# Corrections of a Householder column on TensorE: x spread over the weights' columns in place of row form and broadcast product, at all numbers of blocks

## The chip, the cores and the metric

One NeuronCore of a Trainium2 chip runs the whole program. The metric is the device time of one execution in microseconds (us). The engines are named as in the profile: PE (TensorE matmuls) and PEld (its weight loads), DVE (VectorE), ACT (ScalarE), POOL (GpSimd), SP (SyncE).

## What is computed

The reference normalises the graph matrix `adj` (512 x 512, symmetric), takes the eigenvectors U of that Laplacian, applies a two-layer graph network in this basis to x (16 x 512 x 128, after layer normalisation), and then a layer of eight experts with routing. What matters here is the cut of the first part:

```python
L_norm = d_inv_sqrt[:, None] * L * d_inv_sqrt[None, :]
_, U = jnp.linalg.eigh(L_norm)
agg = jnp.einsum('mn,bnd->bmd', U.T, features)
h = jax.nn.relu(agg @ W1 + b1)
out = h @ W2 + b2
return jnp.einsum('nm,bmd->bnd', U, out)
```

There is no eigensolver on the chip, so the kernel writes one out: Householder reduction of the matrix to tridiagonal form, eigenvalues of that form, its eigenvectors, and the transform back. The change lies in the first of these steps, the function `tridiagonalise`.

## The kernel before

**The work of `tridiagonalise`.** It eliminates 511 columns one after another (`for k in range(COLUMNS)`, the same loop written once for each engine). Column k has a Householder vector x, a norm and from it the scalars s and tau, and a vector w; the matrix should then be updated by v w' + w v'. That update is held back for a panel of `NB_PANEL` = 32 columns: the pairs (v, w) of a panel are kept in `VW`, and at the end of a panel (`end_of_panel` on PE, `update` on DVE, L289 and L489) they are applied to A in one go. Inside a panel a product with the current matrix is therefore the product with the old A plus corrections by the pairs held back. t = k mod 32 is their number in pairs, n = 2t the number of their columns in `WV`. A column with t = 0 has no corrections.

**Blocks.** Rows and columns of A are in blocks of 128. `shape_of(k)` gives w0, the first block still alive, W = 4 - w0, the number of blocks left, and p, the pivot's place in its block. W is 4 for the first 127 columns, then 3, 2 and 1 for 128 each. `parts_of(w0)` divides the columns of A that are left into two parts if W is over 2, and leaves them in one otherwise. With four blocks both parts have 256 columns; with three the first has 128 and the second 256.

**One column, in order.** DVE writes x (L574, `x_ready`). PE then makes the rows of x'A block by block: for each block i a product with 32 columns of weights whose output goes to partitions 32i to 32i+31 (L327), part by part, and between the parts or behind them the sum for the norm (L315). ACT copies each part out of PSUM into `rows` (L402). On DVE `vectors_of(k-1)` finishes the pair before: v into `VW` (L479), m1 = s*a_col + y (L482), then with a scalar of ACT m2 and w (L485, L486, `w_ready`). Then DVE makes the scalars from root and norm (L528 to L533, `scalars_ready`).

**The corrections.** PE waits for w and for ACT's copies, makes x'WV in row form, W products with 32 columns of weights (L338, into a bank of `prow`, which is free only after ACT's copy), and ACT copies it to `zr` (L410). ACT has put the pivot's row of WV into the other half of `zr` (L406). One product with a broadcast selector as weights (L347) then adds up the blocks and spreads both over all partitions: `zz`. DVE multiplies V by `zz` into `C` (L540) and sums C along its last axis (L544) to the corrections of y and of the pivot column, `ya`. The rows of A come back to column form as `pcol`, one product a block with `rows` as weights (L350). With W over 2 DVE adds pcol to the sum (L550). With W of 1 or 2 ACT copies pcol into `C` ahead of the sum (L415), so that the sum has it in.

**The end of a column.** DVE makes x'y (L560). ACT makes sa from the pivot column (L419, `a_pivot_in`), DVE puts both in `mvd` (L562, `dots_in`), PE sums over the partitions (L355), DVE makes the factor op (L571) and from it, from tau*x (`xtm`, ACT, L421 to L424) and from r*y (`rym`, DVE, L564, with a tiny nudge at the next pivot, L568) the next x (L574). ACT also makes es, c0 and c1 (L412, L416, L426) and stores v (L371).

**What sets the order.** Nothing is planned by a program: each engine runs its own list in order, and semaphores order the engines among each other. A wait holds up everything behind it on its engine. On PE, `keep_clock` (L282) puts products of zeros, 512 columns each, into three places of a column: two behind the rows if W is at most 2, four behind pcol, three behind the dots. POOL works on another step alongside (the smallest eigenproblem), and SP has nothing to do here. The lines on which the order of PE rests:

```python
if n:
    if W <= 2:
        keep_clock(FILL_ROWS)
    pe.wait_ge(S["rows_copied"], parts_before[k] + len(parts) - 1)
    pe.wait_ge(S["w_ready"], k)
    for i in range(W):
        last = mm(zrow[len(parts) - 1][32 * i:32 * i + 32, 0:n], x[:, w0 + i, :], WVn[:, w0 + i, :],
                  start=True, stop=True)
```

## Time and profile before

| | |
|---|---|
| median of three runs | 5074.14 us (5070.9 to 5097.83) |
| the profiled execution, its own time | 5064.1 us |
| its span, first to last instruction | 5062.3 us |
| mean granted clock of PE, as a share of full speed | 0.853 |
| busy share of the span: PE, PEld, DVE, ACT, POOL | 70, 35, 74, 50, 29% |
| reduction to tridiagonal form | 54 to 2852 us |

A timeline row gives start and duration in us, the engine, the source line, the operation, and output and inputs by the program's names; x8 at its end says that eight instructions are merged in it. Brackets give idle time ahead of it and what ended it. A product in fp32 shows as two passes, so four products are x8. Starts of PE's passes are recorded, their ends are modelled.

### The profile page before, as it was taken

What the parts mean: (1) busy time and instruction counts of PE and PEld (TensorE: products, weight loads), DVE (VectorE), ACT (ScalarE), POOL (GpSimd) and SP (SyncE); (2) the same over time, 40 slices, a digit from 0 to 9 for tenths busy, and PEclk for the clock granted to TensorE, in tenths of its full rate; (3) what the DMA queues carried; (4) which work ended last, traced back from release to release, by engine and by line L of the source; (5) the groups of instructions that cost most, each with busy time, mean ns of one, the idle gap of its engine ahead of it and who ended that gap; (6) DMA issues with size and microseconds to landing.
All of it is one profiled execution on the core that took longest, in us unless ns stands there. A gap on an engine that the chain in (4) does not pass through costs nothing. (4 is left out here: it accounts for less than half of the span.)

```text
span 5062.3 us, 79789 instructions
## 1 busy us (share of the span) xinstructions
PE 3537.9 (70%) x20204; PEld 1778.7 (35%) x20204; DVE 3726.9 (74%) x17126; ACT 2507.2 (50%) x9471; POOL 1451.3 (29%) x4927
## 2 busy tenths in 40 slices
PE   7899999889988888878877434323240004999999
PEld 4455454444443433333333211101130002445554
DVE  6777787777777777776777788888888895545444
ACT  4666566666666666665666564666630000122121
POOL 0777777777777777000000000000000000000000
PEclk9999899999989999998899766666675557999999
DMA  0000000000000000000000000000000002000000
GB/s 9 2 2 2 1 2 2 1 1 2 1 1 1 1 1 1 1 1 1 1 1 1 1 0 1 0 0 0 0 1 0 0 0 54 0 5 9 7 7 9
DMA packets 17669, 16.81 MB, mean 3 GB/s; under 512 B 1880, under 2 KB 14560, under 8 KB 17248
## 3 DMA queue, kind: packets, MB, share of 16 engines
q1 hardware_dynamic: 17248, 12.02, 0.9%
q8 instruction: 163, 2.67, 0.2%
q14 instruction: 258, 2.11, 0.1%
HBM read 7.83 MB, written 4.19 MB: 2 GB/s over the span
## 5 line engine op out<-in xcount | busy, mean ns | idle before, releaser
L282 PE MATMUL h_trailing<-h_zeros 128*128 128x512 bf16 x4118 | 1169.7, 398 | 0.0
L282 PEld LDWEIGHTS h_trailing<-h_zeros 128*128 128x128 bf16 x4118 | 431.2, 126 | 204.6 <-issue 33.9
L847 PE MATMUL ev_pairs<-ev_sgn,ev_ident_bf 128*128 128x480 bf16 x256 | 125.6, 491 | 538.5 <-ACT ev_sgn L814 538.5
L1133 POOL TENSOR_SCALAR vec_upper<-colnum,rownum 128x128 f32<-128x128 f32 x1 | 0.6, 616 | 1701.8 <-SPq L1000 1701.8
L1603 PE MATMUL ffn_pE<-fWd,ffn_hT 128*128 128x512 f32 x1024 | 487.4, 630 | 0.8 <-ACT ffn_hT L1660 0.8
L327 PE MATMUL h_prow<-A,h_vp 128*32 128x256 f32 (+1 forms) x4336 | 449.2, 382 | 33.6 <-DVE A L499 11.0
L350 PE MATMUL h_dve_bank<-h_sel,h_rows 128*128 128x1 f32 x2552 | 390.1, 250 | 4.7 <-ACT h_rows L402 4.6
L697 POOL TENSOR_TENSOR leaf_qi<-leaf_q,leaf_minus 1x2 f32<-1x2 f32 x540 | 376.8, 698 | 42.2
L880 DVE SCALAR_TENSOR_TENSOR ev_H<-ev_H,ev_ne2s,ev_t 128x120 f32<-128x120 f32 x992 | 341.2, 344 | 35.4
L350 PEld LDWEIGHTS h_dve_bank<-h_sel,h_rows 128*128 128x128 f32 x2552 | 353.7, 195 | 24.0 <-issue 10.1
L802 ACT ACTIVATE ev_H<-ev_shift,ev_dk 128x120 f32<-128x120 f32 x1024 | 302.1, 384 | 59.4 <-DVEq L870 59.4
L402 ACT COPY h_rows<-h_prow 128x256 f32<-128x256 f32 (+3 forms) x766 | 252.8, 330 | 154.7 <-PE h_prow L327 152.3
L355 PE MATMUL h_dve_bank<-h_mvd,ones 128*128 128x3 f32 x1022 | 198.1, 264 | 187.3 <-DVEq L563 183.7
L879 DVE TENSOR_TENSOR ev_t<-ev_H 128x120 f32<-128x120 f32 x1024 | 289.4, 283 | 51.3 <-ACT ev_H L802 10.1
L355 PEld LDWEIGHTS h_dve_bank<-h_mvd,ones 128*128 128x128 f32 x1022 | 164.8, 198 | 433.1 <-DVEq L563 430.3
L1337 PE MATMUL bt_big<-ident,YT 128*128 128x128 f32 x16 | 3.6, 423 | 444.3 <-PEq L1742 444.3
L1603 PEld LDWEIGHTS ffn_pE<-fWd,ffn_hT 128*128 128x128 f32 x1024 | 203.3, 203 | 244.8 <-issue 242.7
L412 ACT ACTIVATE h_sc<-h_half_ident,scales 128x1 f32<-128x1 f32 x511 | 150.5, 295 | 272.6 <-DVEq L534 271.3
L347 PE MATMUL h_z_bank<-h_zr,h_sel_pivot 128*128 128x4 f32 (+30 forms) x990 | 205.6, 289 | 109.9 <-ACT h_zr L410 97.7
L419 ACT ACTIVATE h_sa<-h_ya,h_sc 128x1 f32<-128x1 f32 x511 | 150.5, 294 | 251.1 <-DVE h_ya L544 249.6
L814 ACT ACTIVATE ev_sgn<-ev_H,ev_tiny 128x3960 bf16<-128x3960 f32 (+2 forms) x40 | 118.2, 2954 | 249.8 <-DVEq L895 241.7
L847 PEld LDWEIGHTS ev_pairs<-ev_sgn,ev_ident_bf 128*128 128x128 bf16 x256 | 31.3, 122 | 598.1 <-ACT ev_sgn L814 558.7
(505 smaller groups left out, 8166.7 us busy)
## 6 DMA issues: line engine op xcount, KB each, us to landing
out_y<-X SPq DMA_DIRECT2D x16, 256.0 KB, 2.3
fWd<-in_L_ffn_Wd SPq DMA_DIRECT2D x8, 256.0 KB
A<-in_adj SPq DMA_DIRECT2D x1, 1024.0 KB, 5.2
fW<-in_L_ffn_W SPq DMA_DIRECT2D x1, 256.0 KB
gW<-in_L_gnn_W SPq DMA_DIRECT2D x2, 64.0 KB
X<-in_x SPq DMA_DIRECT2D x4, 0.5 KB, 9.9
gb<-in_L_gnn_b SPq DMA_DIRECT2D x1, 64.0 KB
gb<-in_L_gnn_b SPq DMA_DIRECT2D x1, 0.5 KB
```

Source lines behind the costliest of these rows:

```text
L282: nc.tensor.matmul(spare[:, 0:n], zeros[:, 0:P], zeros[:, 0:n], start=True, stop=True)
L327: last = mm(prow[32 * i:32 * i + 32, part, lo:hi], x[:, w0 + i, :], A[:, w0 + i, lo:hi], start=True, stop=True)
L347: mm(zz[:, :, 0:n], sel_pivot[:, W - 1, p:p + 1].broadcast_to([P, P]), zr[:, :, 0:n], start=True, stop=True).then_inc(S["z_ready"], 1)
L350: last = mm(pcol[:, c:c + 1], rows[:, c * P:(c + 1) * P], sel[:, W - 1:W], start=True, stop=True)
L355: mm(pd, ones[:], mvd[:], start=True, stop=True).then_inc(S["dots_ready"], 1)
L402: copy(rows[0:32 * W, lo:hi], prow[0:32 * W, part, lo:hi]).then_inc(S["rows_copied"], 1)
L697: then(tt(qi[:, i, :], q[:, i, :], Lf.minus[:], ALU.pow))
L802: last = nc.scalar.activation(H[:, r + 1, :], flat(shift[:]), ACT.Identity, bias=dk[:, r:r + 1], scale=-1.0)
L847: nc.tensor.matmul(out, ident_bf[:], rows(at + 1), start=True, stop=False)
L879: c.then(v.tensor_tensor(t[:], H[:, i + 1, :], H[:, i, :], ALU.mult))
L880: c.then(v.scalar_tensor_tensor(H[:, i + 1, :], prev, ne2s[:, i:i + 1], t[:], ALU.mult, ALU.add))
L1603: last = nc.tensor.matmul(pE[:, c % 2, h, :], hT[:, t % 2, j, c * P:(c + 1) * P], G.fWd[:, j, h * N:(h + 1) * N], start=(j == 0), stop=(j ...
```

## The change

The corrections are made without row form. x of a block, one column wide, is read with stride zero as the whole 128 x 128 weights, so that the product with WV gives the block's sum on all 128 partitions at once; the W blocks accumulate in PSUM (`zz[:, 0]`). The pivot's row comes from one more product with a column of the identity, spread in the same way (`zz[:, 1]`). The name `direct` is set to True for every column, so the branches with `not direct` are never taken, and L338, L347, L406 and L410 have no counterpart that runs. `corrections` is defined and not called.

The new function `corrections_everywhere` waits for w. With two parts it stands between two halves of the second part's rows on PE; with one part it stands behind pcol. The zero products behind the rows stay where there is one part. Along with it, m1 moves on DVE from `vectors_of` to the column that it belongs to: behind x'y if W is at most 2, behind `rym` otherwise. The nudge moves from DVE to ACT, with semaphores `rym_ready` and `nudged`, and `xtm_ready` is counted up by the instructions themselves (`xtm_before`). On ACT, v is stored earlier, pcol is copied ahead of es if W is at most 2, and c1 is made ahead of the wait for the pivot column if W is over 2 and at the end otherwise. The diff leaves out the list of semaphore names and two lines that only follow from the rest:

```diff
@@ -269,6 +269,9 @@
         z_before = [0]
         for k in range(COLUMNS):
             z_before.append(z_before[-1] + (1 if k % nb else 0))
+        xtm_before = [0]
+        for k in range(COLUMNS):
+            xtm_before.append(xtm_before[-1] + min(shape_of(k)[1], 2))
         adds_before = {}
         adds = 0
         for k in panels:
...
@@ -308,11 +311,28 @@
                 w0, W, p = shape_of(k)
                 n = 2 * (k % nb)
                 parts = parts_of(w0)
+                direct = True
                 WVn = WV[:, :, 0:n]
 
                 def norm():
                     pe.wait_ge(S["norm_in"], k + 1)
                     mm(nrm, ones[:], mvn[:], start=True, stop=True).then_inc(S["norm_ready"], 1)
+
+                def corrections():
+                    pe.wait_ge(S["rows_copied"], parts_before[k] + len(parts) - 1)
+                    pe.wait_ge(S["w_ready"], k)
+                    for i in range(W):
+                        last = mm(zrow[len(parts) - 1][32 * i:32 * i + 32, 0:n], x[:, w0 + i, :], WVn[:, w0 + i, :],
+                                  start=True, stop=True)
+                    last.then_inc(S["zrow_ready"], 1)
+
+                def corrections_everywhere():
+                    pe.wait_ge(S["w_ready"], k)
+                    for i in range(W):
+                        mm(zz[:, 0, 0:n], x[:, w0 + i, 0:1].broadcast_to([P, P]), WVn[:, w0 + i, :],
+                           start=(i == 0), stop=(i == W - 1))
+                    mm(zz[:, 1, 0:n], ident[:, p:p + 1].broadcast_to([P, P]), WVn[:, w0, :],
+                       start=True, stop=True).then_inc(S["z_ready"], 1)
 
                 pe.wait_ge(S["x_ready"], k + 1)
                 if n == 0:
...
@@ -323,33 +343,34 @@
                 for part, (lo, hi) in enumerate(parts):
                     if n == 0 and k:
                         pe.wait_ge(S["A_updated"], adds_before[k - 1] + part + 1)
-                    for i in range(W):
-                        last = mm(prow[32 * i:32 * i + 32, part, lo:hi], x[:, w0 + i, :], A[:, w0 + i, lo:hi],
-                                  start=True, stop=True)
+                    halves = [(lo, hi)]
+                    if n and part:
+                        halves = [(lo, (lo + hi) // 2), ((lo + hi) // 2, hi)]
+                    for half, (first, end) in enumerate(halves):
+                        if half:
+                            corrections_everywhere()
+                        for i in range(W):
+                            last = mm(prow[32 * i:32 * i + 32, part, first:end], x[:, w0 + i, :],
+                                      A[:, w0 + i, first:end], start=True, stop=True)
                     last.then_inc(S["rows_ready"], 1)
                     if n and part == 0:
                         norm()
-                if n:
-                    if W <= 2:
-                        keep_clock(FILL_ROWS)
-                    pe.wait_ge(S["rows_copied"], parts_before[k] + len(parts) - 1)
-                    pe.wait_ge(S["w_ready"], k)
-                    for i in range(W):
-                        last = mm(zrow[len(parts) - 1][32 * i:32 * i + 32, 0:n], x[:, w0 + i, :], WVn[:, w0 + i, :],
-                                  start=True, stop=True)
-                    last.then_inc(S["zrow_ready"], 1)
+                if n and len(parts) == 1:
+                    keep_clock(FILL_ROWS)
+                if n and not direct:
+                    pe.wait_ge(S["zrow_copied"], z_before[k] + 1)
+                    mm(zz[:, :, 0:n], sel_pivot[:, W - 1, p:p + 1].broadcast_to([P, P]), zr[:, :, 0:n],
+                       start=True, stop=True).then_inc(S["z_ready"], 1)
                 if k:
                     pe.wait_ge(S["dots_taken"], k)
                 for part, (lo, hi) in enumerate(parts):
                     pe.wait_ge(S["rows_copied"], parts_before[k] + part + 1)
-                    if n and part == len(parts) - 1:
-                        pe.wait_ge(S["zrow_copied"], z_before[k] + 1)
-                        mm(zz[:, :, 0:n], sel_pivot[:, W - 1, p:p + 1].broadcast_to([P, P]), zr[:, :, 0:n],
-                           start=True, stop=True).then_inc(S["z_ready"], 1)
                     for c in range(lo // P, hi // P):
                         last = mm(pcol[:, c:c + 1], rows[:, c * P:(c + 1) * P], sel[:, W - 1:W],
                                   start=True, stop=True)
                 last.then_inc(S["pcol_ready"], 1)
+                if n and len(parts) == 1:
+                    corrections_everywhere()
                 keep_clock(FILL_DOTS)
                 pe.wait_ge(S["dots_in"], k + 1)
                 mm(pd, ones[:], mvd[:], start=True, stop=True).then_inc(S["dots_ready"], 1)
...
@@ -397,36 +419,50 @@
                             act.wait_ge(S["transposed"], 2 * ended(k - 1) + 2)
                             copy(panelT[0:2 * nb, 1, w0 * P:N],
                                  prow[0:2 * nb, 1, w0 * P:N]).then_inc(S["transposes_copied"], 1)
+                def corrections_copied():
+                    act.wait_ge(S["zrow_ready"], z_before[k] + 1)
+                    o.settle()
+                    copy(zr[0:32 * W, 0, 0:n], zrow[len(parts) - 1][0:32 * W, 0:n]).then_inc(S["zrow_copied"], 1)
+
                 for part, (lo, hi) in enumerate(parts):
+                    if n and not direct and part:
+                        corrections_copied()
                     act.wait_ge(S["rows_ready"], parts_before[k] + part + 1)
                     copy(rows[0:32 * W, lo:hi], prow[0:32 * W, part, lo:hi]).then_inc(S["rows_copied"], 1)
                     if n and part == 0:
                         square_root()
-                        act.wait_ge(S["w_ready"], k)
-                        o.plain(line(zr[:, 1, 0:n], WV[:, w0, 0:n], ACT.Identity, scale=ident[:, p:p + 1]))
-                if n:
-                    act.wait_ge(S["zrow_ready"], z_before[k] + 1)
-                    o.settle()
-                    copy(zr[0:32 * W, 0, 0:n], zrow[len(parts) - 1][0:32 * W, 0:n]).then_inc(S["zrow_copied"], 1)
-                act.wait_ge(S["scalars_ready"], k + 1)
-                o.plain(line(es, half_ident[:, p:p + 1], ACT.Identity, scale=G.s_b[:, k:k + 1]))
+                        if not direct:
+                            act.wait_ge(S["w_ready"], k)
+                            o.plain(line(zr[:, 1, 0:n], WV[:, w0, 0:n], ACT.Identity, scale=ident[:, p:p + 1]))
                 if n and W <= 2:
                     act.wait_ge(S["pcol_ready"], k + 1)
                     copy(C[:, 0, w0:NC, 0], pcol[:, w0:NC]).then_inc(S["pcol_copied"], 1)
+                if k and W <= 2:
+                    v_stored(k - 1)
+                act.wait_ge(S["scalars_ready"], k + 1)
+                o.plain(line(es, half_ident[:, p:p + 1], ACT.Identity, scale=G.s_b[:, k:k + 1]))
                 o.plain(line(c0, G.tau_b[:, k:k + 1], ACT.Identity, scale=0.5))
+                if W > 2:
+                    o.plain(line(c1, G.tau_b[:, k:k + 1], ACT.Identity, scale=G.s_b[:, k:k + 1]))
+                    if k:
+                        v_stored(k - 1)
                 o.settle()
                 act.wait_ge(S["a_col_ready"], k + 1)
                 line(sa[:, 1:2], a_col[:, w0:w0 + 1], ACT.Identity, scale=es).then_inc(S["a_pivot_in"], 1)
                 x = vp[:, k % 2, :, 0]
-                o.then(line(masked_tau, below[:, p, 0:1], ACT.Identity, scale=G.tau_b[:, k:k + 1]))
+                masked = o.plain(line(masked_tau, below[:, p, 0:1], ACT.Identity, scale=G.tau_b[:, k:k + 1]))
                 if W > 1:
-                    o.plain(line(xtm[:, w0 + 1:NC], x[:, w0 + 1:NC], ACT.Identity, scale=G.tau_b[:, k:k + 1]))
-                o.then(line(xtm[:, w0:w0 + 1], x[:, w0:w0 + 1], ACT.Identity, scale=masked_tau))
-                act.sem_inc(S["xtm_ready"], 1)
-                o.plain(line(c1, G.tau_b[:, k:k + 1], ACT.Identity, scale=G.s_b[:, k:k + 1]))
-                if k:
-                    v_stored(k - 1)
-                o.settle()
+                    line(xtm[:, w0 + 1:NC], x[:, w0 + 1:NC], ACT.Identity,
+                         scale=G.tau_b[:, k:k + 1]).then_inc(S["xtm_ready"], 1)
+                o.upto(masked)
+                line(xtm[:, w0:w0 + 1], x[:, w0:w0 + 1], ACT.Identity, scale=masked_tau).then_inc(S["xtm_ready"], 1)
+                if k + 1 < COLUMNS:
+                    w1, _, p1 = shape_of(k + 1)
+                    nudged = rym[:, w1:w1 + 1]
+                    act.wait_ge(S["rym_ready"], k + 1)
+                    line(nudged, ident[:, p1:p1 + 1], ACT.Identity, scale=-NUDGE, bias=nudged).then_inc(S["nudged"], 1)
+                if W <= 2:
+                    o.then(line(c1, G.tau_b[:, k:k + 1], ACT.Identity, scale=G.s_b[:, k:k + 1]))
             scalars_of_w(COLUMNS - 1)
             v_stored(COLUMNS - 1)
 
...
@@ -468,7 +504,7 @@
             dve.wait_ge(S["x_ready"], 1)
             dve.sem_inc(S["setup"], 1)
 
-            def vectors_of(k, y):
+            def vectors_of(k):
                 w0, W, p = shape_of(k)
                 t = k % nb
                 blocks = slice(w0, NC)
...
@@ -479,7 +515,6 @@
                 o.plain(stt(flat[:, blocks, 2 * t:2 * t + 2 * nb + 2:2 * nb + 1],
                             pivot[:, p, 0:W].unsqueeze(2).broadcast_to(pair), s,
                             vp[:, k % 2, blocks, 0].unsqueeze(2).broadcast_to(pair), ALU.mult, ALU.add))
-                o.plain(stt(m1[:, blocks], a_col[:, blocks], s, y[:, blocks], ALU.mult, ALU.add))
                 o.settle()
                 dve.wait_ge(S["dots_taken"], k + 1)
                 o.then(stt(m2[:, blocks], VW[:, blocks, 0, 2 * t], hh, m1[:, blocks], ALU.mult, ALU.subtract))
...
@@ -558,24 +593,25 @@
                     o.then(dv.tensor_copy(y[:, blocks], pcol[:, blocks]))
                     dve.wait_ge(S["a_col_ready"], k + 1)
                 o.plain(stt(junk[:, 1, blocks], x, 1.0, y[:, blocks], ALU.mult, ALU.mult, accum_out=mvd[:, 0:1]))
+                if W <= 2:
+                    o.plain(stt(m1[:, blocks], a_col[:, blocks], s, y[:, blocks], ALU.mult, ALU.add))
                 dve.wait_ge(S["a_pivot_in"], k + 1)
                 o.then(stt(mvd[:, 1:3], y[:, w0:w0 + 1].broadcast_to([P, 2]), first, sa[:], ALU.mult, ALU.add))
                 dve.sem_inc(S["dots_in"], 1)
-                o.then(stt(rym[:, blocks], y[:, blocks], r, below[:, p, 0:W], ALU.mult, ALU.mult))
-                if k + 1 < COLUMNS:
-                    w1, _, p1 = shape_of(k + 1)
-                    nudged = rym[:, w1:w1 + 1]
-                    o.plain(stt(nudged, ident[:, p1:p1 + 1], -NUDGE, nudged, ALU.mult, ALU.add))
+                stt(rym[:, blocks], y[:, blocks], r, below[:, p, 0:W], ALU.mult, ALU.mult).then_inc(S["rym_ready"], 1)
+                if W > 2:
+                    o.plain(stt(m1[:, blocks], a_col[:, blocks], s, y[:, blocks], ALU.mult, ALU.add))
                 o.settle()
                 dve.wait_ge(S["dots_ready"], k + 1)
                 ts(op, pd[:, 0:1], r, pd[:, 1:2], ALU.mult, ALU.add).then_inc(S["dots_read"], 1)
                 dve.wait_ge(S["dots_read"], k + 1)
-                dve.wait_ge(S["xtm_ready"], k + 1)
+                dve.wait_ge(S["xtm_ready"], xtm_before[k] + min(W, 2))
+                dve.wait_ge(S["nudged"] if k + 1 < COLUMNS else S["rym_ready"], k + 1)
                 stt(x_next, xtm[:, blocks], op, rym[:, blocks], ALU.mult, ALU.subtract).then_inc(S["x_ready"], 1)
                 dve.wait_ge(S["x_ready"], k + 2)
             o.settle()
             o.restart()
-            vectors_of(COLUMNS - 1, y)
+            vectors_of(COLUMNS - 1)
             dve.wait_ge(S["a_col_ready"], COLUMNS)
             o.settle()
             o.restart()
```

## Rows read from the trace of the kernel before

**Rows 1.** Windows by stage: us; busy PE, PEld, DVE, ACT, POOL; clock; DMA share, GB/s.

```profile
54.00:776.00 722.00, 658.14 (x5699) 361.90 (x5697) 565.73 (x2926) 469.95 (x2012) 490.08 (x1680) 0.96 0.01 2
776.00:1490.00 714.00, 641.66 (x4766) 348.95 (x4765) 544.73 (x2968) 458.62 (x2040) 544.73 (x1841) 0.92 0.01 1
1490.00:2188.00 698.00, 579.83 (x3470) 274.73 (x3470) 510.15 (x2828) 465.71 (x2042) 407.81 (x1387) 0.98 0.00 1
2188.00:2852.00 664.00, 533.08 (x2692) 248.75 (x2690) 476.84 (x2820) 415.32 (x1913) 0.00 (x0) 0.94 0.00 1
```

**Rows 2.** Timeline of DVE, one column, four blocks: start, duration (us), engine, line, shapes.

```profile
310.96 0.23 DVE L574 SCALAR_TENSOR_TENSOR h_vp<-h_xtm,h_sc,h_rym 128x4 f32<-128x4 f32 x1
...
311.77 0.21 DVE L482 SCALAR_TENSOR_TENSOR h_m<-h_ya,scales,h_yw 128x4 f32<-128x4 f32 x1
...
312.27 0.24 DVE L486 TENSOR_SCALAR h_VW<-h_m,inverses 128x8 f32<-128x8 f32 x1
...
313.88 0.42 DVE L540 TENSOR_TENSOR h_C<-h_VW,h_z_bank 128x256 f32<-128x256 f32 x1 [0.15 <-PE h_z_bank L347]
314.34 0.43 DVE L544 TENSOR_REDUCE h_ya<-h_C 128x8 f32<-128x264 f32 x1
314.80 0.16 DVE L550 TENSOR_TENSOR h_yw<-h_dve_bank,h_ya 128x4 f32<-128x4 f32 x1
...
315.19 0.22 DVE L562 SCALAR_TENSOR_TENSOR h_mvd<-h_yw,ident,h_sa 128x2 f32<-128x2 f32 x1
...
316.01 0.28 DVE L571 TENSOR_SCALAR h_sc<-h_dve_bank,inverses 128x1 f32<-128x1 f32 x1
316.33 0.23 DVE L574 SCALAR_TENSOR_TENSOR h_vp<-h_xtm,h_sc,h_rym 128x4 f32<-128x4 f32 x1
```

**Rows 3.** Timeline of PE's matmuls, the same column.

```profile
313.44 0.41 PE L347 MATMUL h_z_bank<-h_zr,h_sel_pivot 128*128 128x64 f32 x2
313.68 0.56 PE L350 MATMUL h_dve_bank<-h_sel,h_rows 128*128 128x1 f32 x4
314.10 1.02 PE L282 MATMUL h_trailing<-h_zeros 128*128 128x512 bf16 x4
315.52 0.39 PE L355 MATMUL h_dve_bank<-h_mvd,ones 128*128 128x3 f32 x2 [0.40 <-DVEq L563]
```

**Rows 4.** Timeline of PE's weight loads, the same column.

```profile
311.81 0.30 PEld L315 LDWEIGHTS h_norm_bank<-h_mvn,ones 128*128 128x128 f32 x2 [0.41 <-DVEq L522]
312.12 0.16 PEld L327 LDWEIGHTS h_prow<-A,h_vp 128*32 128x32 f32 x8
312.62 0.19 PEld L338 LDWEIGHTS h_prow<-h_VW,h_vp 128*32 128x32 f32 x8 [0.34 <-ACT h_rows L402]
312.85 0.52 PEld L350 LDWEIGHTS h_dve_bank<-h_sel,h_rows 128*128 128x128 f32 x4
```

**Rows 5.** Timeline of ACT, the same column: the copy of the second part.

```profile
312.83 0.37 ACT L402 COPY h_rows<-h_prow 128x256 f32<-128x256 f32 x1
```

**Rows 6.** Timeline of DVE, column with t = 2, four blocks.

```profile
239.25 0.23 DVE L574 SCALAR_TENSOR_TENSOR h_vp<-h_xtm,h_sc,h_rym 128x4 f32<-128x4 f32 x1
...
243.00 0.22 DVE L562 SCALAR_TENSOR_TENSOR h_mvd<-h_yw,ident,h_sa 128x2 f32<-128x2 f32 x1
```

**Rows 7.** Timeline of DVE, column with t = 16, three blocks.

```profile
1044.80 0.22 DVE L574 SCALAR_TENSOR_TENSOR h_vp<-h_xtm,h_sc,h_rym 128x3 f32<-128x3 f32 x1
...
1048.78 0.22 DVE L562 SCALAR_TENSOR_TENSOR h_mvd<-h_yw,ident,h_sa 128x2 f32<-128x2 f32 x1
```

**Rows 8.** Groups by line: busy us, mean ns | idle before; two blocks, then one.

```profile
L544 DVE TENSOR_REDUCE h_ya<-h_C 128x4 f32<-128x252 f32 (+30 forms) x124 | 36.1, 291 | 28.4 <-ACT h_C L415 27.6
...
L544 DVE TENSOR_REDUCE h_ya<-h_C 128x2 f32<-128x126 f32 (+30 forms) x124 | 27.8, 224 | 24.5 <-ACT h_C L415 20.6
L540 DVE TENSOR_TENSOR h_C<-h_VW,h_z_bank 128x124 f32<-128x124 f32 (+30 forms) x124 | 27.5, 222 | 23.9 <-PE h_z_bank L347 12.5
```

**Rows 9.** Window of L574 alone: us, DVE busy (count), clock, DMA share, GB/s.

```profile
2363.00:2403.00 40.00, 1.32 (x6) 0.50 0.00 1
```

More of the change, by code:

```diff
@@ L256, in tridiagonalise @@
                  "norm_ready", "root_ready", "scalars_ready", "rows_ready", "rows_copied", "zrow_ready",
-                 "zrow_copied", "z_ready", "pcol_ready", "pcol_copied", "xtm_ready", "a_col_ready", "a_pivot_in", "dots_in", "dots_ready", "dots_read", "dots_taken", "w_ready",
+                 "zrow_copied", "z_ready", "pcol_ready", "pcol_copied", "xtm_ready", "a_col_ready", "a_pivot_in", "rym_ready", "nudged", "dots_in", "dots_ready", "dots_read", "dots_taken", "w_ready",
                  "transposed", "transposes_copied", "updates_ready", "A_updated", "leaf_order")
@@ L378, in _ @@
                 parts = parts_of(w0)
+                direct = True
                 if n == 0:
@@ L525, in _ @@
                         o.plain(dv.memset(zr[:, 0, :], 0.0))
-                    vectors_of(k - 1, y)
+                    vectors_of(k - 1)
                 dve.wait_ge(S["root_ready"], k + 1)
```

## The prediction, made before the changed kernel was run

> **What bounds the kernel now.** I read the table of stages first: the reduction to tridiagonal form takes the stretch from 54 to 2852 us, four windows by the number W of 128-column blocks left: 722 us for four blocks, 714 for three, 698 for two, 664 for one [rows 1]. Everything the change touches runs there, and no engine is full in it (vector engine 566 of 722 us, tensor matmuls 658, much of that zero matmuls that fill gaps). It is a loop of 511 dependent columns, so what counts is the chain inside one column, and I read the timelines of single columns, counting from the moment x is ready (end of L574). An example is the 17th column of a panel (t = 16, where t is the number of vector pairs held back) with four blocks: x ready at 311.19, next x at 316.56, so 5.37 us [rows 2].
>
> In that column w is ready at 1.32 us (end of L486). The tensor engine then makes the corrections in row form, ACT copies them, the broadcast product L347 ends at 313.85, and the vector engine multiplies (L540) at 2.69 and sums (L544) until 3.58. L550, which adds the row sums of A to it, starts at 3.61, right behind the sum [rows 2, 3]. The other input of L550 is the second batch of L350, whose four passes are over at 314.24, that is 3.05 [rows 3]. **So pcol has about half a microsecond of slack**, because A's rows for both parts go through the tensor engine before w is even ready. From L562 (4.00) to the next x there is a fixed tail of 1.37 us [rows 2].
>
> **The price of a pass.** All of this is fp32, and one product shows as two passes. With narrow 128x32 weights eight passes load within 0.16 to 0.19 us, since different blocks go to different columns of the array. With full 128x128 weights two loads take 0.30 and four 0.52 us: 0.11 us from one to the next, each 0.19 long [rows 4]. The change turns W narrow products plus one full one into W+1 full ones: 10 passes instead of 8 narrow and 2 full ones with four blocks, 8 with three, 6 with two, 4 with one. The moving side is at most 62 columns and hides under the load, as it does in L350 with one column.
>
> A rule speaks against even that price. The Trainium skill, page "TensorE: Matmul & The Clock Gate", section "Part 3: Packing small matmuls — row/col tiling", says that a weight load overlaps a running matmul only if it goes to another row group. By it full-height loads would stand one behind another, 0.19 us each. The rows of L350 show 0.11, so the trace doesn't agree, and the sum doesn't use it.
>
> **Four blocks, step by step** (us after x).
> - The multiply-add L482 leaves the path to w: 0.21 long, 0.09 of it under its predecessor, so w is ready 0.13 earlier, at 1.19. The root and the scalar chain wait for the norm, and that stays where it is.
> - First half of the second part's rows: narrow, 128 columns, before w is there; free.
> - The wait for w now stands in the middle of the rows on the tensor queue. L338's first load comes 0.11 after w [rows 2, 4], so the first correction loads at 1.31, the tenth at 1.31 + 9 x 0.11 = 2.30, and the result is ready at 2.63. L540 could start at 2.66; the vector engine itself is not there before 2.68. Gain here: 0.01 to 0.03.
> - Behind the corrections the second half of the rows is queued. From L315's second load to L327's first are 0.20 us [rows 4]: they start at 2.50. I allow 0.43 for the two passes over 128 columns, as L347 takes 0.41 for 64 [rows 3], so they end at 2.93. Before, ACT could start its copy of them at 1.64 [rows 5].
> - ACT copies the part (hand-over 0.06, between the 0.03 from L347's end to L540 and the 0.10 below; duration 0.37 [rows 2, 3, 5]): ends 3.36. On ACT es, c0, c1 and the store of v come behind it, and sa would be done by 4.3 to 4.35, just in time.
> - Four L350 passes: load at 3.41, end at 4.03. A wait of the vector engine on the tensor engine costs 0.10 (L355 ends 315.91, L571 starts 316.01 [rows 2, 3]): L550 at 4.13 instead of 3.61. L562 needs 0.29 behind it (then bound by the vector engine, no longer by sa): **4.42 instead of 4.00**.
> - The zero matmuls behind L350 (four, 0.21 us apart [rows 3]) end at 4.74, when the dots are wanted at 4.75: no further delay, with no reserve.
> - Tail: the nudge goes to ACT, which gets rym at L562 + 0.6, and is done 0.2 before L574 wants it; m1 takes its place on the vector engine under the wait for the dots. Both free; if the cover went, 0.2 at most.
>
> So L562 is at 4.42 whatever t is. Before, it moves with t because L540 and L544 do: 3.52 at t = 2 [rows 6], 4.00 at t = 16, 0.034 per column, and reaches 4.42 at t of 28. The loss falls from 0.9 to nothing: (28 x 0.9 / 2) / 31 = 0.41 per column, by 123 columns with corrections = **+50 us**.
>
> **Three blocks.** Two passes fewer (0.22), a copy 0.02 shorter, a slightly shorter start: L562 at about 4.15. Before 3.76 at t = 16 [rows 7], and the scalar chain gains about 0.1 in the last columns. Mean 0.37, by 124 columns: **+46 us**.
>
> **Two and one block.** Here the rows are one part, and the change moves pcol ahead of the corrections, so ACT's copy into C is long done when the sum wants it. L544's idle time released by L415 is 27.6 and 20.6 us [rows 8], less about 0.04 for 124 ordinary hand-overs (5 us): 22.6 and 15.6. The corrections (six or four full passes) would be ready at about 2.55 and 1.9 us, before the vector engine reaches L540 at 2.6 to 2.7: hidden. With one block L540's 12.5 us of waiting for z [rows 8] mostly goes, and L528 moves up by 0.09; I take 9 us for both. Bounds: nothing and 12.5 + 11. Together **-23 and -25 us**. m1 goes under the wait for sa (0.2), free. Fifteen panel ends: w 0.13 earlier, -2 us.
>
> **Sum:** 50 + 46 - 23 - 25 - 2 = +46 us. Against the profiled execution (5064.1, span 5062.3) that is 5110; the median of the three runs, 5074.14, is 10 above it, and on that scale the forecast is **5120 us**.
>
> **Rivals.**
> 1. *The passes hide and the kernel is faster.* Should full loads of a one-column broadcast cost about as little as narrow ones (0.01 instead of 0.11), or should the second half of the rows get ahead of the corrections, pcol would be ready by about 3.2 and never decide. It decides from the point where pcol comes before L544's end, 3.58 at t = 16. Then four blocks gain 0.02, three 0.1 to 0.15: -2 - 15 - 48 - 2 = -67, or 5007 us. For it: L347 already loads a broadcast column. Against it: that load costs the same as any full one [rows 4]. Chance 0.11.
> 2. *The granted clock comes back.* The mean granted clock is 0.96, 0.92, 0.98 and 0.94 in the four windows [rows 1], which with levels of 1.2 and 2.4 GHz makes 58 + 114 + 28 + 80 = 280 us at 1.2. In a stretch of 40 us at a granted clock of 0.50, six columns fit, 6.7 us each [rows 9], against 5.2 in the mean of 664 us by 128 columns: by that share, 62 us are lost to the low level. The new gaps of the tensor engine with three and four blocks are smaller (some 0.6 us a column instead of 1.1), so 20 to 45 us may return: 5075 to 5100, within no change or just above. Chance 0.17.
> 3. *The clock is lost with one and two blocks.* There the tensor engine waits some 1.0 us for the dots instead of 0.6. If eighty more columns ran at the low level, at 6.7 instead of 5.2 us, that is +120 us: 5240. The point from which it decides is some thirty such columns. Chance 0.05.
> 4. *Loads one after another,* 0.19 instead of 0.11: +0.8 in 123 columns, +0.65 in 124, and with two blocks the corrections would come after L540: 5375 us or so. This is what the skill's page on TensorE would give. Chance 0.02, as rows 4 speak against it.
>
> **How the numbers follow.** The forecast itself has 0.65; its unknowns (start of the second half +-0.1, the hand-over 0.04 or 0.10, gains with two and one block from 25 to 71) make +-25 us: 5095 to 5150. The range reaches to rival 2 and a little way towards 3: 5070 to 5165. A measurement can tell about 0.5%, 25 us, from no change: above 5099.5 is slower, below 5048.8 faster. Faster is rival 1 (0.11) and a remainder (0.02): 0.13. Same is most of rival 2 and the low edge of the forecast: 0.19. The rest, 0.68, is slower.
>
> **What the changed profile would show.** With four blocks, ten full loads about 0.11 apart from 1.3 to 2.3 us; ACT's second copy near 3.0 instead of 1.65; L550's counterpart released by the tensor engine and not by the sum; columns of 5.8 us whatever t is (5.5 with three blocks), where they now run from 4.9 to 5.9. With one and two blocks, no idle time before the sum released by the copy into C, and columns 0.2 shorter. I am wrong if L550 still follows the sum at once, if the passes are 0.05 or 0.19 apart, or if the dots start late behind zero matmuls.

## The result: slower, through a clock that the forecast had the other way round

The changed kernel takes 5497.66 us (median of four, 5462.85 to 5506.76) against 5072.52: 1.0796 times the time before, with a 95% interval of 1.0744 to 1.0848. The forecast was 5120, in a range from 5070 to 5165. The profiled execution took 5462.85 us, its span is 5461.1, and the mean granted clock fell from 0.853 to 0.782. What comes after the reduction takes the same time as before, 2211 us against 2210.

The windows by number of blocks, as in [rows 1] (us; busy PE, PEld, DVE, ACT, POOL; granted clock; DMA share, GB/s):

```profile
54.00:1012.00 958.00, 928.10 (x6563) 584.46 (x6687) 537.32 (x2800) 423.32 (x1892) 628.69 (x2166) 0.74 0.00 1
1012.00:1945.00 933.00, 893.05 (x5421) 546.17 (x5502) 524.09 (x2838) 422.83 (x1920) 708.89 (x2433) 0.69 0.00 1
1945.00:2612.00 667.00, 566.11 (x3406) 307.70 (x3468) 489.56 (x2698) 415.33 (x1921) 89.25 (x309) 0.99 0.00 1
2612.00:3250.00 638.00, 504.48 (x2642) 278.24 (x2692) 462.40 (x2695) 390.63 (x1793) 0.00 (x0) 0.93 0.00 1
```

Four blocks take 958 us instead of 722 and three 933 instead of 714; two take 667 instead of 698, one 638 instead of 664. So +455 and -57 us. The last two are the forecast's -23 and -25 to within 10 us. The first two were to be +96, and their clock is the news: 0.74 and 0.69, where it had been 0.96 and 0.92. With levels of 1.2 and 2.4 GHz that is 498 and 578 us at the lower one, against 58 and 114.

**A column at the high level.** First PE's matmuls in the 27th column of a panel (t = 26, four blocks, x ready at 496.33), then DVE:

```profile
497.62 1.09 PE L332 MATMUL h_z_bank<-h_VW,h_vp 128*128 128x52 f32 x8
498.55 0.39 PE L334 MATMUL h_z_bank<-h_VW,ident 128*128 128x52 f32 x2
498.87 0.43 PE L353 MATMUL h_prow<-A,h_vp 128*32 128x128 f32 x8
499.22 1.17 PE L369 MATMUL h_dve_bank<-h_sel,h_rows 128*128 128x1 f32 x8
```

```profile
497.28 0.23 DVE L521 TENSOR_SCALAR h_VW<-h_m,inverses 128x8 f32<-128x8 f32 x1
...
499.63 0.59 DVE L579 TENSOR_REDUCE h_ya<-h_C 128x8 f32<-128x424 f32 x1
500.50 0.16 DVE L585 TENSOR_TENSOR h_yw<-h_dve_bank,h_ya 128x4 f32<-128x4 f32 x1 [0.27 <-PE h_dve_bank L369]
...
500.78 0.22 DVE L599 SCALAR_TENSOR_TENSOR h_mvd<-h_yw,ident,h_sa 128x2 f32<-128x2 f32 x1
...
501.93 0.23 DVE L610 SCALAR_TENSOR_TENSOR h_vp<-h_xtm,h_sc,h_rym 128x4 f32<-128x4 f32 x1
```

Counted from x: w 1.18 (forecast 1.19), ten passes from 1.29, the second half of the rows at 2.54 (2.50), the eight pcol passes over at 4.06 (4.03), L585, which was L550, at 4.17 (4.13), L599, which was L562, at 4.45 (4.42). The column is 5.82 us, as forecast (5.8). Compare [rows 2, 3]: L585 no longer follows the sum, whose end is 500.22; it waits for pcol. Over the whole stretch that wait is 108.9 us (group by line; busy and mean ns | idle before and its releaser):

```profile
L585 DVE TENSOR_TENSOR h_yw<-h_dve_bank,h_ya 128x4 f32<-128x4 f32 x123 | 20.0, 162 | 109.8 <-PE h_dve_bank L369 108.9
```

**A column at the low level.** PE in a column with t = 5, x ready at 89.04, and then both columns as windows:

```profile
91.72 1.88 PE L332 MATMUL h_z_bank<-h_VW,h_vp 128*128 128x10 f32 x8
93.45 0.58 PE L334 MATMUL h_z_bank<-h_VW,ident 128*128 128x10 f32 x2
93.96 0.65 PE L353 MATMUL h_prow<-A,h_vp 128*32 128x128 f32 x8
94.54 1.87 PE L369 MATMUL h_dve_bank<-h_sel,h_rows 128*128 128x1 f32 x8
96.65 1.49 PE L285 MATMUL h_trailing<-h_zeros 128*128 128x512 bf16 x3 [0.24 <-issue]
```

```profile
89.04:99.02 9.98, 9.74 (x53) 6.34 (x53) 3.81 (x22) 3.41 (x16) 0.00 (x0) 0.50 0.01 2
496.33:502.15 5.82, 5.70 (x53) 3.68 (x53) 4.51 (x22) 3.32 (x16) 4.65 (x14) 1.00 0.01 4
```

Every full pass is twice as far from the next (eight in 1.9 us where they took 1.1), and all of them are on the path now, so the column takes 9.98 us. From 91.7 to 96.4 the engine does little but load weights: ten passes over 10 columns, eight over one, and between them one piece of rows. The last zero products behind run until 98.1, after the dots are wanted (L599 ends at 97.01): the prediction had named that as a sign of being wrong. Note that PE is busy 9.74 of 9.98 us, at half the clock. The Trainium skill, "Perfetto Trace Analysis", section "Identifying the Most-Contended Engine", warns that busy time of the matmul row is no measure of how close TensorE is to its roof; the trace agrees, with 928 of 958 us busy at a clock of 0.74.

**Which columns are low.** It goes by t, and almost alike from panel to panel. Here is the second panel with four blocks, first the 23 columns with t from 1 to 23, then the eight with t from 24 to 31:

```profile
302.72:484.15 181.43, 176.98 (x1196) 112.29 (x1219) 93.40 (x507) 77.04 (x346) 138.02 (x474) 0.68 0.00 1
484.15:532.73 48.58, 47.55 (x418) 30.00 (x424) 36.81 (x176) 26.57 (x121) 36.90 (x127) 0.96 0.01 2
```

A column takes 7.9 us in the mean in the first stretch and 6.1 in the second. The products are the same in number and order; what grows with t is n, the columns streamed in each correction product, 2 to 46 in the first stretch and 48 to 62 in the second. With three blocks the same split gives clocks of 0.64 and 0.80 over all panels.

### The profile page after: what moved, and what is told of

Its sections match the earlier page's. It is cut to its first block and busy times, and to the rows that moved or that the text cites. A ratio compares the mean times of both kernels' runs of the same rounds, so it can differ in the third digit from the quotient of the medians.

```text
span 5461.1 us, 79922 instructions
## 1 busy us (share of the span) xinstructions
PE 4011.2 (73%) x21602; PEld 2260.6 (41%) x21932; DVE 3643.1 (67%) x16616; ACT 2349.4 (43%) x8991; POOL 1435.4 (26%) x4927
## 5 line engine op out<-in xcount | busy, mean ns | idle before, releaser
L285 PE MATMUL h_trailing<-h_zeros 128*128 128x512 bf16 x3790 | 1298.7, 458 | 42.1 <-issue 30.3
L285 PEld LDWEIGHTS h_trailing<-h_zeros 128*128 128x128 bf16 x4118 | 485.5, 140 | 266.8 <-issue 144.9
L353 PE MATMUL h_prow<-A,h_vp 128*32 128x256 f32 (+1 forms) x6064 | 555.1, 361 | 30.1 <-DVE A L534 11.0
L369 PEld LDWEIGHTS h_dve_bank<-h_sel,h_rows 128*128 128x128 f32 x2552 | 412.7, 221 | 152.5 <-issue 105.6
L369 PE MATMUL h_dve_bank<-h_sel,h_rows 128*128 128x1 f32 x2552 | 435.5, 272 | 19.0 <-ACT h_rows L431 19.0
L332 PE MATMUL h_z_bank<-h_VW,h_vp 128*128 128x10 f32 (+30 forms) x2472 | 414.9, 298 | 1.5
L376 PEld LDWEIGHTS h_dve_bank<-h_mvd,ones 128*128 128x128 f32 x1022 | 228.7, 248 | 411.7 <-DVEq L600 361.1
L332 PEld LDWEIGHTS h_z_bank<-h_VW,h_vp 128*128 128x128 f32 x2472 | 363.1, 217 | 63.7 <-issue 48.8
L353 PEld LDWEIGHTS h_prow<-A,h_vp 128*32 128x32 f32 x6064 | 166.1, 118 | 361.1 <-DVE h_vp L610 324.1
L606 DVE TENSOR_SCALAR h_sc<-h_dve_bank,inverses 128x1 f32<-128x1 f32 x511 | 144.3, 282 | 231.7 <-PE h_dve_bank L376 225.8
```

Of the source, the lines that this page charges most:

```text
L285: nc.tensor.matmul(spare[:, 0:n], zeros[:, 0:P], zeros[:, 0:n], start=True, stop=True)
L332: mm(zz[:, 0, 0:n], x[:, w0 + i, 0:1].broadcast_to([P, P]), WVn[:, w0 + i, :], start=(i == 0), stop=(i == W - 1))
L353: last = mm(prow[32 * i:32 * i + 32, part, first:end], x[:, w0 + i, :], A[:, w0 + i, first:end], start=True, stop=True)
L369: last = mm(pcol[:, c:c + 1], rows[:, c * P:(c + 1) * P], sel[:, W - 1:W], start=True, stop=True)
L376: mm(pd, ones[:], mvd[:], start=True, stop=True).then_inc(S["dots_ready"], 1)
```

## The experiments

Theory 1: the chain costs what the forecast said, and the rest is granted clock, lost since the engine streams few columns in the middle of a column of the matrix. Rivals: gaps, weight loads as such, the order, or the moves of m1 and nudge. All but f are edits of the changed kernel; f is one of the kernel before. Each ratio is to the kernel before as it ran along with that experiment, at 5075 to 5092 us.

**a: row form with three and four blocks**

```diff
-                direct = True
+                direct = W <= 2
...
-                            corrections_everywhere()
+                            corrections_everywhere() if direct else corrections()
```

(`direct` is set so on PE and on ACT.)

> Edit: x spread over the weights only with one and two blocks; with three and four the corrections go back to row form and the broadcast product (row products between the two halves of the second part's rows). Theory 1 (the whole loss is in the columns with three and four blocks; the gain with one and two is real and independent): the windows for four and three blocks return to about 715 and 700 us at a granted clock of 0.92 to 0.96, those for two and one stay at 667 and 638: 4990 to 5010 us, faster than before by 60 to 80. Rival (the side moves, m1 and the nudge, carry part of the loss): the first two windows stay above 760 us each and the total above 5100.

Measured: 4937.61 us, 0.9714 of before (0.9655 to 0.9773).

```profile
54.00:765.00 711.00, 643.95 (x6557) 356.93 (x6681) 546.30 (x2796) 486.81 (x2136) 479.27 (x1634) 0.98 0.01 2
765.00:1433.00 668.00, 592.06 (x5423) 326.17 (x5508) 527.35 (x2842) 498.92 (x2169) 508.30 (x1734) 1.00 0.01 2
1433.00:2102.00 669.00, 567.69 (x3408) 308.94 (x3471) 491.51 (x2700) 416.50 (x1923) 452.88 (x1540) 0.99 0.00 1
2102.00:2718.00 616.00, 476.66 (x2640) 262.94 (x2690) 460.80 (x2689) 388.69 (x1790) 0.00 (x0) 0.99 0.00 1
```

The loss is all in three and four blocks. The first two windows are shorter than before, not only back to it, and the total is some 50 us below the range that I expected, so this is a miss on the low side: the moves gain, and the clock is 0.98 and more throughout.

**e: the moves alone, no spread anywhere** (ACT's `corrections_copied()` too is called again with one part)

```diff
-                direct = True
+                direct = False
...
-                            corrections_everywhere()
+                            corrections()
...
                     keep_clock(FILL_ROWS)
+                    corrections()
...
-                if n and len(parts) == 1:
-                    corrections_everywhere()
```

> Edit: everything of the change but the spread of x: row form, copy and broadcast product at all numbers of blocks, row products between the halves with two parts; m1, the nudge, c1 and the store of v stay where the change put them. Theory 1: the moves are nearly free and give a little: windows of 715, 700, 698 and 650 us, total 5030 to 5060. Rival (the gain with one and two blocks comes from the moves, not from pcol going ahead): the windows for two and one block fall to 667 and 638 us here too.

Measured: 4949.57 us, 0.9744 (0.9682 to 0.9807). A miss, and the rival is nearly right: the windows for two and one block are 673 and 624 us without any spread. What the spread adds with one and two blocks, a against e, is 12 us. That is about what the runs scatter, but the windows agree with it (669 and 616 us in a, at the same clock of 0.99).

**f: the kernel before with m1 alone moved**

```diff
-                o.plain(stt(m1[:, blocks], a_col[:, blocks], s, y[:, blocks], ALU.mult, ALU.add))
...
+                if W <= 2:
+                    o.plain(stt(m1[:, blocks], a_col[:, blocks], s, y[:, blocks], ALU.mult, ALU.add))
```

(with three and four blocks it stands behind `rym`, ahead of the wait for it.)

> Edit: the kernel before with m1 alone moved (behind x'y with one and two blocks, under the nudge's wait with three and four); row form, copy, broadcast product, ACT's order and the nudge on DVE stay. e, with all the moves and no spread, ran in 4950 us, 97% of before. Theory m (w ready 0.13 us earlier is what e gained, since row product, copy, broadcast product, pcol and its copy into C all hang behind w): one and two blocks at 5.13 and 4.80 us at t of 16 instead of 5.24 and 4.93, three blocks 5.0 instead of 5.13, total 4950 to 5010. Rival (the gain came from ACT's new order and the nudge on ACT): 5060 to 5090.

Measured: 4997.51 us, 0.9853 (0.9817 to 0.9889). Two blocks 684 and one 628 us. The sum's idle time with two blocks and with one:

```profile
L543 DVE TENSOR_REDUCE h_ya<-h_C 128x4 f32<-128x252 f32 (+30 forms) x124 | 36.1, 291 | 19.8 <-ACT h_C L415 12.4
```

```profile
L543 DVE TENSOR_REDUCE h_ya<-h_C 128x2 f32<-128x126 f32 (+30 forms) x124 | 27.8, 224 | 21.3 <-ACT h_C L415 15.5
```

In [rows 8] ACT's copy into C released 27.6 and 20.6 us of it; here 12.4 and 15.5, though pcol stands where it stood. So an operation of 0.2 us ahead of w held up part of the chain behind w. In total time f gains 78 us where e gains 142, but some of that is clock (one block ran at 1.00 here, 0.94 before). Columns at the full clock tell it apart (table below): f has 8 and 12 us of e's 14 and 20 with two and one block, 13 us with three, and nothing with four, where the window is 729 us against 722. What makes up the rest of e's gain was not taken apart.

**b: 64 columns streamed in each correction product**

```diff
-                        mm(zz[:, 0, 0:n], x[:, w0 + i, 0:1].broadcast_to([P, P]), WVn[:, w0 + i, :],
+                        mm(zz[:, 0, :], x[:, w0 + i, 0:1].broadcast_to([P, P]), WV[:, w0 + i, :],
...
-                    mm(zz[:, 1, 0:n], ident[:, p:p + 1].broadcast_to([P, P]), WVn[:, w0, :],
+                    mm(zz[:, 1, :], ident[:, p:p + 1].broadcast_to([P, P]), WV[:, w0, :],
```

> Edit: each correction product streams all 64 columns of the pairs instead of the n in use; same number of products, same order, what lies beyond n is not read. Theory 1 (the tensor engine's clock is granted lower because the corrections and pcol stream few columns for 2 us of a column; the columns with t of 24 and more, where n is 48 to 62, ran at 5.82 us): more time at the high level with three and four blocks, granted clock there from 0.74 and 0.69 to above 0.85, columns of 5.82 and 5.5 us at most t, total 5130 to 5300 us. Rival (the clock falls because of gaps or of the many weight loads, whatever is streamed): clock and total unchanged within 30 us of 5490. The passes stay 0.11 us apart, so at a clock of 1 a column costs the same.

Measured: 5223.26 us, 1.0264 (1.0204 to 1.0325); 274 us less than the changed kernel.

```profile
54.00:852.00 798.00, 771.76 (x6556) 484.79 (x6681) 536.41 (x2796) 420.45 (x1890) 534.91 (x1835) 0.94 0.01 2
852.00:1715.00 863.00, 816.06 (x5428) 494.98 (x5512) 522.49 (x2846) 424.25 (x1923) 657.69 (x2232) 0.79 0.00 1
```

Nothing but streamed columns was added, and with four blocks the clock is back at 0.94 and the window at 798. It is the columns with small t that gain: in the second panel those with t from 1 to 23 take 143 us at 0.93, where the changed kernel took 181 at 0.68. The rival (gaps, or the weight loads as such) falls there, since neither changed. With three blocks the clock stays at 0.79, short of the 0.85 expected.

**g: 128 columns streamed** (V beside W of the block's pair tile, in the product with the identity too; only the W sums are read)

```diff
+        zz_all = z_bank[:, 0:8 * nb].rearrange("p (a j) -> p a j", a=2)
+        zz = zz_all[:, :, 2 * nb:4 * nb]
...
+                        mm(zz_all[:, 0, :], x[:, w0 + i, 0:1].broadcast_to([P, P]),
+                           VW[:, w0 + i, :, :].rearrange("p a j -> p (a j)"),
```

> Edit: each correction product streams 128 columns (the whole pair tile of a block, V beside W), in the changed kernel's order; only the W sums are read. A pass should take 0.13 instead of 0.11 us, 0.2 a column. Theory 1 (streamed columns hold the clock; 64 were enough with four blocks, not with three): clock above 0.93 in both first windows, columns of 6.05 and 5.7 us flat, windows of 830 and 760 us, total 5140 to 5170, better than b's 5223 although every pass is longer. Rival (with three blocks the clock falls for another reason): the window for three blocks stays above 850 us at a clock near 0.8.

Measured: 5059.97 us (median of ten), 0.9954 (0.9924 to 0.9984). Windows, and the eight loads of one column's corrections:

```profile
54.00:850.00 796.00, 770.69 (x6556) 486.03 (x6681) 536.20 (x2793) 420.41 (x1889) 514.69 (x1771) 0.95 0.01 2
850.00:1587.00 737.00, 682.16 (x5426) 414.26 (x5512) 518.05 (x2846) 423.45 (x1922) 559.65 (x1922) 1.00 0.01 1
```

```profile
368.99 0.97 PEld L333 LDWEIGHTS h_z_bank<-h_VW,h_vp 128*128 128x128 f32 x8 [0.20 <-DVE h_VW L524]
```

The clock holds at 0.95 and 1.00. The loads are as close as before (0.97 us for eight), so my 0.13 for a pass was too much: columns are 5.89 and 5.59 us, not 6.05 and 5.7, and the total is 80 us below my range. **So at a held clock the chain can be read,** as an estimate from the windows. The window of three blocks is 23 us over that of before; before had lost about a quarter of its 114 us at the low level (30 us), and the longer streams take 0.06 us a column (7 us): 23 + 30 - 7 = +46, as forecast. With four blocks it is 74 + 15 - 7, less some 33 us for g's own 80 us at the low level: +49, for a forecast of +50. The columns at the full clock (table below) say nearly the same: 60 and 54 us, less 7 each.

**d: all rows ahead of the corrections** (and 64 columns streamed, as b)

```diff
-                    if n and part:
-                        halves = [(lo, (lo + hi) // 2), ((lo + hi) // 2, hi)]
...
+                if n and len(parts) == 2:
+                    corrections_everywhere()
```

> Edit: x spread over the weights everywhere and 64 columns streamed (as b), but with three and four blocks both halves of the second part's rows stand ahead of the corrections, with no halving. Theory 1 (at the full clock the loss is the second half of the rows queued behind ten or eight full passes): pcol is ready at about 3.65 us with four blocks and 3.2 with three, so columns of 5.4 us up to t of 17 and as before the change from there; with the clock held, windows of 740 and 680 us, total 4960 to 5010. Rival (the passes themselves cost, wherever they stand; or the 18 full passes in a row, with few columns, lower the clock more): the window for four blocks stays at 798 us or above and the total above 5200.

Measured: 4962.7 us, 0.9749 (0.9688 to 0.981). Both this and the windows are as theory 1 had them. Windows, and DVE in a column with t = 5:

```profile
54.00:797.00 743.00, 709.08 (x5619) 435.95 (x5703) 542.07 (x2800) 434.01 (x1892) 498.26 (x1707) 0.99 0.01 2
797.00:1466.00 669.00, 630.68 (x4698) 379.52 (x4758) 525.64 (x2838) 435.62 (x1920) 509.74 (x1730) 0.99 0.01 1
```

```profile
268.34 0.23 DVE L610 SCALAR_TENSOR_TENSOR h_vp<-h_xtm,h_sc,h_rym 128x4 f32<-128x4 f32 x1
...
271.71 0.24 DVE L579 TENSOR_REDUCE h_ya<-h_C 128x8 f32<-128x88 f32 x1
272.35 0.16 DVE L585 TENSOR_TENSOR h_yw<-h_dve_bank,h_ya 128x4 f32<-128x4 f32 x1 [0.39 <-PE h_dve_bank L369]
...
273.77 0.23 DVE L610 SCALAR_TENSOR_TENSOR h_vp<-h_xtm,h_sc,h_rym 128x4 f32<-128x4 f32 x1
```

L585 starts 3.78 us after x, 0.4 earlier than in the changed kernel, and the column takes 5.43. With three blocks the whole cost at the high level is gone with the rows queued behind the corrections: columns are as long as in a. With four blocks about half of it is (table below); at t = 5 a column took 5.00 us before, 5.85 in b and takes 5.43 here. The full passes cost the rest. Eighteen full passes in a row do not lower the clock here, with 64 columns in ten of them: it is 0.99 in both windows, where b, with the same columns streamed, had 0.94 and 0.79. So the order decides on the clock as well, and streamed columns are not all of it. Whether d's order would hold it with n columns, without any wider stream, was not run.

**c and n: one product of zeros more,** inside the corrections (c) or between pcol's two batches (n), with three and four blocks

```diff
+                        if W > 2 and i == 1:
+                            keep_clock(N)
```

```diff
+                    if n and part:
+                        keep_clock(N)
```

> Edit: one product of zeros with 512 columns more, inside the corrections, with three and four blocks alone. It stands on the path: 0.21 us a column at the high level, 0.43 at the low one. Theory 1 (few streamed columns lower the clock): columns of 6.0 us with four blocks and 5.7 with three, clock above 0.9, total 5150 to 5250 us although work was added. Rival (clock not decided by what is streamed there): slower than the changed kernel by 247 x 0.3 = 75 us, about 5570.

> Edit: the changed kernel with one product of zeros (512 columns) between the two batches of pcol, with three and four blocks, where the tensor engine waits for ACT's copy. At the high level it costs at most 0.15 us a column. c, with the same product inside the corrections, was no help with four blocks (1143 us for the window instead of 958) and some with three (870 instead of 933). Theory 1 in its plain form (any streamed columns in the poor stretch hold the clock): 5150 to 5350. Rival (a product of zeros prolongs the column at the low level by more than it gives, whatever its place; only columns streamed under the weight loads, which cost nothing, help): 5480 to 5650.

Measured: 5552.59 us, 1.09 (1.0822 to 1.0977), and 5563.4 us, 1.0946 (1.0885 to 1.1006). Windows of c, then of n:

```profile
54.00:1197.00 1143.00, 1109.04 (x6679) 712.34 (x6804) 536.57 (x2796) 427.59 (x1890) 751.16 (x2589) 0.61 0.00 1
1197.00:2068.00 871.00, 824.21 (x5541) 499.76 (x5637) 523.88 (x2846) 423.45 (x1923) 661.57 (x2273) 0.80 0.00 1
```

```profile
54.00:1259.00 1205.00, 1169.87 (x6679) 751.47 (x6804) 536.60 (x2794) 429.14 (x1890) 797.78 (x2757) 0.57 0.00 1
1259.00:2084.00 825.00, 793.63 (x5542) 471.78 (x5636) 522.19 (x2844) 423.34 (x1922) 627.42 (x2147) 0.83 0.00 1
```

Both totals are where the rivals had them. With three blocks both windows are shorter than the changed kernel's 933 us, with a clock of 0.80 and 0.83. With four they are much longer, at 0.61 and 0.57: most columns there take 10.2 us. So the plain form of theory 1, that any streamed columns help, fell. Columns streamed under weight loads cost next to no time (b, g); a product of zeros costs its own, twice as much at the low level, and prolongs a column that is low already. Why that decides with four blocks and not with three stays open.

**l: two zero products behind pcol instead of four,** with three and four blocks

```diff
-                keep_clock(FILL_DOTS)
+                keep_clock(FILL_DOTS // 2 if W > 2 else FILL_DOTS)
```

> Edit: the changed kernel with two instead of four products of zeros behind pcol, with three and four blocks. At the low clock the four end some 0.4 us after the dots are wanted. Theory Z (zero products that come late are part of the price of the low level: 0.4 us in each of some 120 columns): 5440 to 5460, 50 us below the changed kernel. Rival (with fewer streamed columns the low level is granted longer still): 5520 to 5650.

Measured: 5672.18 us, 1.1141 (1.107 to 1.1211). The rival was right, by 22 us beyond its range: the clock goes to 0.61 and 0.54. What the late zero products cost at the low level is less than what they hold.

```profile
54.00:1122.00 1068.00, 1033.36 (x6304) 635.56 (x6429) 537.04 (x2796) 426.80 (x1892) 719.10 (x2482) 0.61 0.00 1
1122.00:2155.00 1033.00, 1006.58 (x5189) 623.58 (x5252) 524.46 (x2841) 422.62 (x1920) 707.42 (x2425) 0.54 0.00 1
```

**h: as a, without the halving**

```diff
-                    if n and part:
-                        halves = [(lo, (lo + hi) // 2), ((lo + hi) // 2, hi)]
...
                 if n and not direct:
+                    corrections()
```

> Edit: as a (row form with three and four blocks), but the second part's rows in one piece again, the row products behind them. It tells whether the halving or the moves brought the first two windows from 722 and 714 to 711 and 668 us and their time at the low clock from 168 to 30 us. Theory M (the moves): within 15 us of a's 4938. Rival (the halving): the window for three blocks back to about 700 us, total 4970 to 4990.

Measured: 4969.71 us, 0.9748 (0.9683 to 0.9812): between the two expectations. The windows are 734 and 680 us against a's 711 and 668, at clocks of 0.93 and 0.97, while columns at the high level are equal (5.36 and 5.0 us at t = 16): the halving shortens no column, and the difference between the two traces is granted clock. It is small: the intervals of a and h overlap, and h's fastest run, 4947 us, lies among a's (4930 to 4952).

**Columns at the full clock, side by side.** For each t from 1 to 31, the median of the columns that ran at a granted clock of 0.98 or more, and then the mean over t, in us. (The changed kernel has too few such columns with three and four blocks; g stands for it.) One step of 0.01 us is 1.2 us in a window.

| | four | three | two | one block |
|---|---|---|---|---|
| before | 5.41 | 5.16 | 5.26 | 4.95 |
| f, m1 alone | 5.41 | 5.05 | 5.19 | 4.85 |
| e, all moves | 5.38 | 5.03 | 5.14 | 4.78 |
| a, spread with two and one | 5.40 | 5.03 | 5.08 | 4.73 |
| g, spread, 128 columns | 5.90 | 5.60 | 5.08 | 4.74 |
| d, spread, rows ahead | 5.63 | 5.03 | 5.08 | 4.74 |

## Why the forecast was wrong

- **The passes:** right. 0.11 us each with broadcast weights too, ten and eight of them. Rival 4, loads one after another, did not come; the Trainium skill, "TensorE: Matmul & The Clock Gate", section "Part 3: Packing small matmuls — row/col tiling", has a load overlap a running matmul only in another row group; the trace does not agree, as full-height loads follow each other every 0.11 us here, as they did before.
- **The queue on PE:** right. Rows, pcol and L562 landed within 0.04 us of the forecast, and d shows that the order is the cause of all of the cost with three blocks and of half of it with four. By g the chain costs 49 and 46 us, for 50 and 46. Rival 1 did not come.
- **m1's move:** under-priced. I had w ready 0.13 us earlier, but priced it at nothing with two blocks and at a part of 9 us with one. By f it is worth 8 and 12 us there, and 13 with three blocks. With four it is worth nothing, near the 0.01 to 0.03 us a column of the sum.
- **One and two blocks:** the size was right (-31 and -26 us for -23 and -25), the mechanism mostly not, so that the agreement is luck. I credited it to pcol going ahead of the corrections. e gets to 673 and 624 us without that; at the full clock the moves give 14 and 20 us, and the new order with the spread some 6 to 8 more. Two causes could each remove the same wait, and I priced one.
- **The failed step:** the sum has no term for the granted clock with three and four blocks. It was left as it was before, and only a gain was allowed for, in rival 2, as "the new gaps of the tensor engine with three and four blocks are smaller". The gaps did become smaller (64 us in the window of four blocks before, 30 after), and the clock fell from 0.96 and 0.92 to 0.74 and 0.69. I counted idle time. In the stretch of corrections and pcol the engine hardly idles and streams next to nothing, and in most columns with such a stretch the lower clock was granted. Only for one and two blocks did I allow for a loss at all (rival 3), and there none came beyond what before had (0.99 and 0.93 for 0.98 and 0.94; with the same code the window of one block ran at 0.99 in a, in 616 us instead of 638). Of the 455 us, 96 are the chain by the forecast, which g bears out, and about 359 the clock: g, which streams more and changes nothing else, gives back 438 us of 5498, part of before's own loss among it. Shown is that wider streams (b, g) and, with 64 columns, another order (d) bring the clock back. Open is why zero products behind pcol help (l) and one more of them hurts with four blocks (c, n).
- **The cost of a low column** was taken from before, 6.7 against 5.2. With PE's passes on the path it is 9.98 against 5.82, so each low column cost nearly three times as much as I had priced, even where their number had been guessed.

## What to carry to other kernels

- A change that replaces narrow, packed products by full ones with few moving columns had two prices here: 0.11 us a pass, and the clock for everything around. Ask what the engine streams in the stretch, not whether it is busy; and try moving columns that hide under the weight loads, which cost 0.06 us a column here and gave back 438 us.
- Price a clock loss by the passes that are on the path after the change. When a wait has two possible causes that go together, undo each alone: here the moves, with 0.2 us on DVE ahead of w the largest known part, did most of what the new order was to do.
- Where the second batch of an input is queued behind new work, move the whole batch ahead: d against b is 260 us, in the chain and in the clock. The best version here is a, 4938 us: spread with one and two blocks, row form else, with the moves; e, without any spread, is as good within the scatter.

## What the hardware showed beyond that

The same work at the same t can run at either level, and it stays at one for long. Here are the eight columns with t from 20 to 27 in two neighbouring panels of n, with the same 425 recorded matmuls, 5.8 us a column and then 10.3:

```profile
553.51:600.22 46.71, 45.75 (x425) 29.69 (x432) 35.51 (x177) 26.57 (x121) 35.33 (x124) 1.00 0.01 2
821.64:903.90 82.26, 80.33 (x425) 51.89 (x432) 35.70 (x176) 27.28 (x121) 62.03 (x219) 0.50 0.00 1
```

In the second of these panels 26 columns in a row are low. A likely reading is that a low stretch keeps itself up, since passes twice as far apart make the poor part of a column longer; no run tests it. And the clock answers to order with the same columns streamed: b and d have 0.94 and 0.79 against 0.99 and 0.99.
